# Two-layer graph attention: variance, last row and casts rearranged between the layers

**Profiler page.** How to read it: one execution, slowest core, us unless ns; L and a number is a source line. 1 busy time by engine, 2 the same in 40 slices (tenths; PEclk the granted TensorE clock), 3 DMA queues, 4 the chain that set the end, 5 groups by cost and what they waited for, 6 DMA issues and landing times.

```text
span 1420.5 us, 79476 instructions
## 1 busy us (share of the span) xinstructions
PE 1351.3 (95%) x29250; PEld 1339.9 (94%) x29250; DVE 1155.0 (81%) x4210; ACT 1255.7 (88%) x1749; POOL 527.7 (37%) x1031
## 2 busy tenths in 40 slices
PE   8599999999999999999996769999999999999998
PEld 7499999999999999999996669999999999999998
DVE  3888988988988889898887687777777777777776
ACT  3688999999999999999993499999999999999994
POOL 2136656655666566566551001111111111111112
PEclk9699999999999999999998779999999999999999
DMA  8679999999999999999993210000000000000000
GB/s 184 181 119 189 199 193 206 203 200 194 205 199 203 200 197 202 199 203 198 197 193 81 93 41 7 6 7 7 7 7 7 7 7 7 7 7 6 7 7 11
DMA packets 116720, 156.21 MB, mean 110 GB/s; under 512 B 47744, under 2 KB 48128, under 8 KB 116672
## 3 DMA queue, kind: packets, MB, share of 16 engines
q0 software_dynamic: 74224, 136.09, 53.2%
q1 hardware_dynamic: 41872, 17.39, 4.8%
q10 hardware_dynamic: 576, 2.10, 0.4%
HBM read 285.48 MB, written 4.26 MB: 204 GB/s over the span
## 4 chain that ended last, share of the span: by engine, by line
PE 91%; DVE 4%; issue 2%; DMA 1%; ACT 1%; SPq 0%; POOL 0%; DVEq 0%; ACTq 0%; POOLq 0%
PE acc_steep L641 35%; PE acc_shallow L641 34%; PE pack L626 20%; PE feat L586 1%; DMA thresholds<-threshold 1%; PE turn L560 1%; DVE work L949 0%; DVE steep_values L859 0%; PE feat L589 0%; DMA a_cols<-in_L_gnn_a 0%; DVE late L707 0%; DVE adj_in L846 0%; DVE packed_adj L846 0%; ACT steep_values L411 0%; DVE late L716 0%
## 5 line engine op out<-in xcount | busy, mean ns | idle before, releaser
L399 ACT ACTIVATE sign<-thresholds,s_row 128x1024 bf16<-128x1024 f32 x1024 | 1085.8, 1143 | 15.0 <-DMA thresholds<-threshold 12.0
L641 PE MATMUL acc_steep<-steep_values,work 128*128 128x130 f16 x8192 | 567.2, 221 | 10.7 <-DVE work L949 8.6
L641 PE MATMUL acc_shallow<-shallow_values,work 128*128 128x130 f16 x8192 | 559.2, 220 | 2.3 <-issue 2.3
L641 PEld LDWEIGHTS acc_steep<-steep_values,work 128*128 128x128 fp8e4 x8192 | 485.9, 98 | 13.0 <-issue 10.2
L641 PEld LDWEIGHTS acc_shallow<-shallow_values,work 128*128 128x128 fp8e4 x8192 | 480.7, 97 | 2.6 <-issue 2.5
L626 PE MATMUL pack<-powers,sign 128*128 128x8 bf16 x8192 | 440.1, 166 | 11.8 <-issue 9.3
L626 PEld LDWEIGHTS pack<-powers,sign 128*128 128x128 bf16 x8192 | 386.6, 96 | 10.6 <-issue 10.6
L295 POOL DMA_DIRECT2D adj_in<-in_adj x512 | 289.2, 567 | 149.7 <-PE pack L626 65.0
L310 POOL TENSOR_SCALAR e_mid<-e_mid 128x64 f32<-128x64 f32 x128 | 75.2, 588 | 619.4 <-DVE e_mid L989 619.3
L626 PE MATMUL pack<-powers,adj_in 128*128 128x8 bf16 x4096 | 265.6, 166 | 10.4 <-issue 8.6
L626 PEld LDWEIGHTS pack<-powers,adj_in 128*128 128x128 bf16 x4096 | 246.3, 96 | 13.8 <-issue 13.6
(11 more groups left out here) (171 smaller groups left out, 714.3 us busy)
## 6 DMA issues: line engine op xcount, KB each, us to landing
adj_in<-in_adj POOLq DMA_DIRECT2D x512, 256.0 KB, 7.5
thresholds<-threshold SPq DMA_DIRECT2D x16, 512.0 KB, 6.9
packed_adj<-in_x_turned ACTq DMA_DIRECT2D x4, 512.0 KB, 5.8
x_in<-in_x SPq DMA_DIRECT2D x64, 32.0 KB, 5.3
x_after_layer<-x_out SPq DMA_DIRECT2D x64, 32.0 KB, 4.1
x_in<-x_after_layer SPq DMA_DIRECT2D x64, 32.0 KB, 1.8
out_x<-x_out SPq DMA_DIRECT2D x64, 32.0 KB, 1.5
adj_in<-x_after_layer POOLq DMA_DIRECT2D x2, 512.0 KB, 7.8
```

What stands on the lines that cost most here:

```text
L399: nc.scalar.activation(sign[:, c % SIGN_SLOTS, :], thresholds[:, c * CHUNK:(c + 1) * CHUNK], ACT.Sign, bias=s_row[:, bass.ds(k, 1)]).then_ ...
L641: mm = pe.matmul(acc[w][:, 0:values.shape[2] * C1], work[:, w, b, :], values[:, b, :, :].rearrange("p t c -> p (t c)"), start=(b == 0), st ...
```

**Timings so far.**

| what | value |
|---|---|
| median of three runs | 1423.67 us |
| the profiled execution: its own time, and its span | 1422.18 us, 1420.5 us |
| TensorE matmul, busy share of the span | 95% |
| ScalarE, VectorE, GpSimd, busy share | 88%, 81%, 37% |
| mean granted TensorE clock | 0.97 of full speed |
| chain that ended last | TensorE 91%, VectorE 4%, issue 2% |

**Task.**

```python
# x is 8192 x 64 (f32), adj 8192 x 8192 (0 or 1); layer 0: slope 0.2, layer 1: slope 0.01
for W, a, slope in ((W0, a0, 0.2), (W1, a1, 0.01)):
    h = maximum(layernorm(x), 0)                 # (x - mean) / sqrt(var + 1e-5), by row
    Wh = h @ W                                   # 64 x 64
    e = leaky_relu((Wh @ a[:64])[:, None] + (Wh @ a[64:])[None, :], slope)
    e = where(adj > 0, e, -huge)
    x = x + elu(softmax(e, axis=1) @ Wh)
```

**Change tried.** In layer 1, groups 8 to 15 of the features take their variance as layer 0 does: ScalarE also squares the turned rows, TensorE multiplies them by the column of means, and VectorE adds the epsilon out of the accumulator. Parts 0 and 1 of the rows keep the old way; their sums, the weights' squares and the centring of part 2 move from ahead of the feature loop into it. The standard deviation is taken in two pieces, blocks 0 to 55 before group 14 and blocks 56 to 63 after the last group. The last row tile's sums and epilogue move into VectorE's branch. ScalarE's first two steep casts stand ahead of the first signs in both layers, and each further cast follows one sign.

```diff
@@ -67,6 +67,8 @@
 
     NORM_PARTS = [(BLOCKS * a // 8, BLOCKS * b // 8) for a, b in ((0, 2), (2, 4), (4, 7), (7, 8))]
     LAST = len(NORM_PARTS) - 1
+    SUMMED = NORM_PARTS[1][1]
+    EARLY = NORM_PARTS[LAST][0]
     GROUP = 4
     VB = BLOCKS // VALUE_PARTS
     GROUPS = BLOCKS // GROUP
@@ -167,7 +169,6 @@
         norm_ready = sem("norm_ready")
         centred = sem("centred")
         squared = sem("squared")
-        var_ready = sem("var_ready")
         thr_rows_ready = sem("thr_rows_ready")
         steep_scaled = sem("steep_scaled")
         shallow_scaled = sem("shallow_scaled")
@@ -363,7 +364,7 @@
                 src = turn[g % 2][:, 0:2 * P]
                 here = slice(2 * (g % 2), 2 * (g % 2) + 2)
                 ins = nc.scalar.activation(hT[:, here, :].rearrange("p a b -> p (a b)"), src, ACT.Relu)
-                if l == 0:
+                if l == 0 or g * GROUP >= SUMMED:
                     ins = nc.scalar.activation(sqT[:, here, :].rearrange("p a b -> p (a b)"), src, ACT.Square)
                 ins.then_inc(hT_ready, 1)
 
@@ -372,19 +373,17 @@
                 cols, sd, wT, dT = small[l]
 
                 for g in range(2 * l, GROUPS):
-                    if l == 1 and g == 7:
-                        square(LAST)
-                    if l == 1 and g == 11:
-                        act.wait_ge(var_ready, 1)
-                        nc.scalar.activation(cols[:, 1, :], cols[:, 0, :], ACT.Sqrt).then_inc(std_ready, 1)
+                    if l == 1 and g * GROUP == EARLY:
+                        act.wait_ge(feat_read, GROUPS + EARLY // GROUP)
+                        nc.scalar.activation(cols[:, 1, 0:EARLY], cols[:, 0, 0:EARLY], ACT.Sqrt).then_inc(std_ready, 1)
                     features(l, g)
 
                 act.wait_ge(norm_done, l + 1)
                 nc.scalar.activation(one_col[:, 4:5], turn[0][:, 2 * P:2 * P + 1], ACT.Sqrt, scale=F / 2.0
                                      ).then_inc(norm_ready, 1)
-                if l == 0:
-                    act.wait_ge(feat_read, GROUPS)
-                    nc.scalar.activation(cols[:, 1, :], cols[:, 0, :], ACT.Sqrt).then_inc(std_ready, 1)
+                act.wait_ge(feat_read, GROUPS * (l + 1))
+                b0 = EARLY if l == 1 else 0
+                nc.scalar.activation(cols[:, 1, b0:], cols[:, 0, b0:], ACT.Sqrt).then_inc(std_ready, 1)
                 act.wait_ge(exp_args, l + 1)
                 d = sd[:, :, 1]
                 nc.scalar.activation(cols[:, 2, :], d, ACT.Exp, bias=one_col[:, 1:2], scale=1.0)
@@ -426,18 +425,18 @@
 
                 def start(narrow):
                     act.wait_ge(thr_rows_ready, l + 1)
-                    first_signs(0, 1)
                     if narrow:
                         cut_steep_narrow(0)
                         cut_steep_narrow(1)
-                        first_signs(2)
+                        first_signs(0)
                         cut_steep_narrow(2)
-                        first_signs(3)
+                        first_signs(1)
                         cut_steep_narrow(3)
                     else:
                         for n in range(len(WIDE_CUTS)):
                             cut_steep_wide(n)
-                        first_signs(2, 3)
+                        first_signs(0, 1)
+                    first_signs(2, 3)
                     first_signs(4, 5)
                     read_words(0)
                     first_signs(6, 7)
@@ -526,7 +525,6 @@
                     tiles(False)
                 scaled_sums(TILES - 1, 1, True)
                 if l == 0:
-                    square(2)
                     features(1, 0)
                     features(1, 1)
                 negative_exp(TILES - 1)
@@ -585,7 +583,7 @@
                     for q in range(2):
                         mm = pe.matmul(feat[g % 2][:, q * w:(q + 1) * w], hT[:, 2 * (g % 2) + q, :],
                                        wpair.rearrange("p a b -> p (a b)"), start=True, stop=True)
-                    for q in range(2 if l == 0 else 0):
+                    for q in range(2 if l == 0 or g * GROUP >= SUMMED else 0):
                         mm = pe.matmul(feat[g % 2][:, 2 * (w + q):2 * (w + q) + 2], sqT[:, 2 * (g % 2) + q, :],
                                        pair_mean[:], start=True, stop=True)
                     mm.then_inc(feat_done, 1)
@@ -602,7 +600,7 @@
                 pe.wait_ge(thr_ready, l + 1)
                 pe.transpose(acc[0][0:BLOCKS, 0:P], cols[:, 7, :], identity[:]).then_inc(thr_turned, 1)
 
-                pe.wait_ge(inv_ready, l + 1)
+                pe.wait_ge(inv_ready, 1 + 2 * l)
                 for b in range(BLOCKS):
                     mm = pe.matmul(acc[1][0:1, 0:F], inv_std[:, b:b + 1], xs[:, b, :], start=(b == 0),
                                    stop=(b == BLOCKS - 1))
@@ -715,10 +713,10 @@
                 dve.wait_ge(squared, h + 1)
                 link(nc.vector.tensor_reduce(cols[:, 0, b0:b1], scratch[1][1][:, b0:b1, :], AX.X, ALU.add))
 
-            def invert_std(l):
-                dve.wait_ge(std_ready, l + 1)
-                nc.vector.reciprocal(inv_std[:], small[l][0][:, 1, :]).then_inc(inv_ready, 1)
-                dve.wait_ge(inv_ready, l + 1)
+            def invert_std(l, n, b0, b1):
+                dve.wait_ge(std_ready, n)
+                nc.vector.reciprocal(inv_std[:, b0:b1], small[l][0][:, 1, b0:b1]).then_inc(inv_ready, 1)
+                dve.wait_ge(inv_ready, n)
 
             def copy_turned_weights(l):
                 dve.wait_ge(wt_done, l + 1)
@@ -758,37 +756,42 @@
                     nc.vector.tensor_copy(powers[:], powers_f[:])
                     dve.wait_ge(params_in, 16 * 5)
                     copy_turned_weights(0)
-                square_weights(l)
                 if l == 0:
+                    square_weights(0)
                     pair_weights(0)
-                else:
-                    sum_squares(2)
 
                 for g in range(GROUPS):
-                    if l == 1 and g == 6:
-                        centre(3)
-                    if l == 1 and g == 9:
-                        sum_squares(3)
-                        nc.vector.tensor_scalar(cols[:, 0, :], cols[:, 0, :], 1.0 / F, EPS, ALU.mult, ALU.add
-                                                ).then_inc(var_ready, 1)
-                    if l == 1 and g == 13:
-                        invert_std(1)
+                    if l == 1 and g == 15:
+                        invert_std(1, 2, 0, EARLY)
                     dve.wait_ge(feat_done, GROUPS * l + g + 1)
                     here = slice(GROUP * g, GROUP * (g + 1))
                     src = feat[g % 2][:, 0:GROUP * (F + 2)].rearrange("p (b c) -> p b c", b=GROUP)
                     nc.vector.tensor_copy(xs[:, here, :], src[:, :, 0:F])
                     ins = nc.vector.tensor_copy(sd[:, here, :], src[:, :, F:F + 2])
-                    if l == 0:
+                    if l == 0 or g * GROUP >= SUMMED:
                         ins = nc.vector.tensor_scalar(cols[:, 0, here],
                                                       feat[g % 2][:, GROUP * (F + 2):GROUP * (F + 3)], EPS,
                                                       None, ALU.add)
                     ins.then_inc(feat_read, 1)
+                    if l == 1 and g == 1:
+                        centre(2)
+                    if l == 1 and g == 3:
+                        sum_squares(0)
+                        square_weights(1)
+                    if l == 1 and g == 5:
+                        sum_squares(1)
+                        link(nc.vector.tensor_scalar(cols[:, 0, 0:SUMMED], cols[:, 0, 0:SUMMED], 1.0 / F, EPS,
+                                                     ALU.mult, ALU.add))
+                    if l == 1 and g == 7:
+                        centre(3)
                     if l == 0 and g >= GROUPS - 4:
                         masks(0, 0, g - (GROUPS - 4))
                 s, d = sd[:, :, 0], sd[:, :, 1]
 
                 if l == 0:
-                    invert_std(0)
+                    invert_std(0, 1, 0, BLOCKS)
+                else:
+                    invert_std(1, 3, EARLY, BLOCKS)
                 dve.wait_ge(feat_read, GROUPS * (l + 1))
                 link(nc.vector.tensor_tensor(d, d, inv_std[:], ALU.mult))
                 link(nc.vector.tensor_reduce(one_col[:, 12:13], d, AX.X, ALU.min))
@@ -1070,6 +1073,8 @@
                     tile(TILES - 3, 1, narrow)
                     tile(TILES - 2, 0, narrow, next2=False)
                     tile(TILES - 1, 1, narrow, next1=False, next2=False)
+                    shallow_sums(TILES - 1)
+                    epilogue(TILES - 1, narrow)
 
                 dve.wait_ge(flag_ready, l + 1)
                 is_narrow = dve.value_load(flag[0:1, l:l + 1])
@@ -1084,16 +1089,6 @@
                     start(False)
                     assert done[0] == narrow_links, (done[0], narrow_links)
                     tiles(False)
-                if l == 0:
-
```

(8 more changed lines are left out.)

**Estimate beforehand.** TensorE was taken to bound both layers, with the change acting where it idles, between layers and at each layer's start. Terms +1 - 2.7 - 2.5 - 0.2 = -4.4 us gave 1419.3 us, range 1415 to 1425.

**After the run.** New time over old: 0.9955, so close to no change.

The changed kernel takes 1416.77 us (median of 16 runs, 1411.45 to 1421.24), the kernel before 1424.59 us (16 runs, 1420.46 to 1428.1). The ratio is 0.9955 with a 95% interval of 0.9941 to 0.9968: 6.4 us less (4.6 to 8.4). The profiled execution took 1415.94 us, with a span of 1414.3 us.

The account below looks back on a forecast made before the run.

Parts of the forecast that it names:

- Casts, layer 1: At layer 1's start, VectorE's 3.59 us wait for the first cast goes; ScalarE's signs come close to binding; 2.7 us off.
- Casts, layer 0: At layer 0's start, the same order of casts and signs as in layer 1; estimated 2.5 us off.
- Features: Between the layers: 9.9 us off, 13.3 us on, some 2.4 us hidden under TensorE; about 1 us later.
- the pace of groups 8 to 15: In layer 1's feature loop, these groups take layer 0's 1.32 us each instead of about 0.74; 4.6 us more.
- The wait for the root ahead of group 14: In the feature loop, the root before group 14 waits for group 13's copy; about 1.5 us more.
- The way out of the branch: Between the layers, 3.03 us of issue read as VectorE's jump out of its branch; it stays.
- That an earlier start helps: Between the layers, VectorE's first feature copy starts near 777.4 instead of 783.93, 6.5 us earlier.
- The end: At the end of the kernel, the change gives 0.2 us.
- The way to slower: Half clock costs the last eight groups another 1 us each, signs eat the casts' gain; near 1428 us; slower 0.09.

**Why the prediction was right, and which of its terms was not.**

The forecast was 1419.3 us in a range of 1415 to 1425, made of +1 us for the features, -2.7 us for the casts in layer 1, -2.5 us for the casts in layer 0 and -0.2 us at the end, 4.4 us in all. The kernel took 1416.77 us, 6.4 us less than before by the ratio (0.9955, 0.9941 to 0.9968). The direction and the range held; one term, the features, had the wrong sign.

The main cause is the order of casts and signs on ScalarE. In the old order the first two casts of the steep values stood behind the signs of the first two chunks, and those signs waited for the threshold row's store and reload (6.60 us of idle time in layer 1). VectorE in turn waited 3.59 us for the cast, and everything up to the first product hangs on that VectorE work. A cast needs nothing of the threshold row. With the new order alone the kernel took 1416.89 us (ratio 0.9949, 0.9931 to 0.9968), and with everything but the new order 1422.48 us (0.9993, 0.9971 to 1.0014).

- **Casts, layer 1: -2.7 us forecast.** The wait of 3.59 us goes, as was said: from the threshold copy to the first product 24.16 us instead of 27.93, 3.77 us less. With the old order this stage took 26.72 to 27.98 us in three profiles, by when the row landed, so the gain lies between 2.6 and 3.8 us. The product then runs 0.77 us longer, because its stretch at the lower clock is longer: 8 matmuls on the chain still took 0.89 us at 829.3 us, 4.5 us after its first matmul, where in the kernel before they were at 0.49 us from 4.4 us on. Net -3.0 us. The forecast had taken something off the wait because ScalarE's signs would come close to binding. In the changed kernel's profile they don't bind: the chain goes over VectorE to the first product and over TensorE behind it. With the new order alone they do: there the clock rose sooner, TensorE waited for a sign (0.21 us, with 1.14 us of the sign on the chain), and the first product took 7.57 us against 6.91 before the change. So some 0.7 us go back in both, once to the clock and once to the signs.
- **Casts, layer 0: -2.5 us forecast.** The trace has 2.0 us at the start (29.15 to 27.19 us). That a gain is left at the end is shown: with the new order in layer 0 alone the ratio was 0.9976 (0.9958 to 0.9994), 3.4 us less, and the interval of 0.9 to 6.0 us takes in these 2.0 us. The casts of both layers, 5.2 us forecast, come to 5.0 us in the stages, in part by luck: one term was 0.3 us too small and the other 0.5 us too large.
- **Features: +1 us forecast, the step that failed.** The stage from the start of layer 0's last product to the deviation (VectorE's product of the feature sums with the inverse deviation) took 33.26 us instead of 34.55, 1.3 us less. The mis-sized term is the pace of groups 8 to 15. It was taken from layer 0, 1.32 us a group; layer 1 turns its blocks with shorter matmuls (0.28 us on the chain against 0.54 in layer 0) and took 1.07 us (0.28 turning, 0.45 features, 0.34 means). Eight groups at 0.25 us less are 2.0 us of the 2.3 us missed. The stage itself bears this out when it is cut at the copy of group 8. From the first copy to that one it took 11.55 us instead of 9.54, 2.0 us more, and the forecast's terms for this half come to 1.9 us. From there to the deviation it took 9.61 us instead of 6.81, 2.8 us more, where its terms come to 5.6 us. The wait for the root ahead of group 14, put at 1.5 us, was about right: the features of group 14 began 2.44 us after those of group 13, 1.4 us beyond the pace. With the means' matmuls doubled a group took 1.51 us, so the pace is TensorE's.
- **The way out of the branch.** The 3.03 us of issue between the layers were read as VectorE leaving its branch. That holds: with the last row's epilogue put back behind the branch, 3.27 us of issue stand ahead of that epilogue, instead of 2.98 us ahead of the first feature copy. "Branching breaks sequential prefetch", says the Trainium skill (Runtime: NRT & Kernel Launch, Instruction fetch mechanics): a branch to a target that isn't held yet stalls until it has been fetched by DMA. The trace agrees as far as it goes: the DMA queue for instructions (q14) moved one to three packets in this gap, the first 1.0 to 1.1 us after its start, in all eight kernels. That the packets are VectorE's, and that the 3 us are spent on them, isn't shown.
- **That an earlier start helps.** In part. The first feature copy came 12.10 us after the start of layer 0's last product instead of 18.20, 6.1 us earlier where 6.5 us were forecast. Most of that is paid back, as the sums and the centring that stood ahead of it now stand between the copies. With the epilogue behind the branch the first copy came after 9.82 us, and the copy of group 13 was still 1.70 us earlier than in the changed kernel, counted from the same start. Then the last two groups ran at the lower level (granted clock 0.57, feature matmuls of 1.16 us for 0.72), and the stage took 33.11 us all the same. What the earlier start would bring with those groups at the upper level isn't shown.
- **The end: -0.2 us forecast.** From the last product's start to the last store's issue 8.57 us before and 8.54 us after: nothing, since VectorE leaves its branch while TensorE still multiplies (it waits 3.68 and 3.64 us for that product).
- **The way to slower.** Half clock through all of the last eight groups was seen in no profile. Through the last two it was, with the doubled matmuls and with the epilogue behind the branch. The features' gain itself holds in every pair of profiles. Counted on VectorE, from the last step of the row before the last to the deviation, the stage took 30.32, 30.55 and 32.17 us with the old feature code in three profiles, and 28.89 to 29.03 us with the new code in four: 1.3 to 3.3 us less. The time with everything but the new cast order (0.9993, 0.9971 to 1.0014) can't tell this from zero.

The sum from the stages is -3.0 - 2.0 - 1.3 = -6.3 us, against 6.4 us measured. That it comes so near is luck in part: the stages are those of one profile of each kernel, and the interval of the measured gain is 4.6 to 8.4 us. Layer 0's tiles took 2.0 us less and the program's first stage 1.9 us more in these two profiles, both within what other executions show; they cancel.

**What to carry to other kernels.**

In a queue that runs in order, look at what stands behind a wait that it doesn't need: two casts behind two signs put a DMA's round trip on the path at no gain, and moving them ahead was worth more than the whole rearrangement of the features. Take the pace of a borrowed loop from the pieces that this stage really runs, not from a sister stage. And a start that comes 6 us earlier is worth only what is left of it at the end of the stage: here 1.3 us, as the work that was moved out of its way stands in the stage's loop instead.

**What the runs showed of the hardware.**

- Leaving VectorE's branch around layer 0's tiles showed 2.88 to 3.27 us of issue in all eight kernels, with different code around it. Leaving the small branch around the epilogue alone showed 0.24 us, so it isn't the price of any branch. Where the engine would have waited anyway, it cost less: with the epilogue behind the branch its first sum started 7.78 us after the start of the last product, against 7.33 us in the changed kernel, 0.45 us later.
- In each of the eight gaps at layer 0's end the DMA queue for instructions (q14) moved a packet 1.0 to 1.1 us after the start. The profile doesn't say for which engine.
- TensorE's clock changed the time of the same feature code: from the first feature copy to VectorE's product with the inverse deviation it took 16.35 us in the kernel before and 18.24 us with the new cast order alone. In the latter the granted clock was 0.84 from 790 to 800 us, in the kernel before 1.00. TensorE had stood idle for 2.16 us while the last part was centred and squared, and its next feature matmuls took 1.12 us a group; in the kernel before it stood for 2.09 us at the same place, and they took 0.72 us.
- From one execution to the next layer 0's 64 tiles took 692.2 to 699.9 us, more than the change is worth. A stage cut out of the trace can agree far better: from copy to first product in layer 1 it was 24.15 to 24.17 us in five kernels with the new order. With the old order, where the stage hung on the reload, it was 26.72 to 27.98 us in three.
